# Merge phases of a graph network: eight PSUM banks and eight chosen tiles, sums three choices behind

### What is the reference?

```python
msg = x[src]
agg = jax.ops.segment_sum(msg, dst, num_segments=n_nodes)
deg = jax.ops.segment_sum(jnp.ones((src.shape[0], 1), x.dtype), dst, num_segments=n_nodes)
agg = agg / jnp.maximum(deg, 1.0)
return agg @ Wl.T + bl + x @ Wr.T
```

### What does the change do?

The rings of PSUM banks and of `same` grow from four to eight, and VectorE's sum of a step stands behind the choice three steps later instead of two.

```diff
+LAG = 3
...
-        same = s.sb("same", [P, 4, SPAN])
+        same = s.sb("same", [P, 8, SPAN])
...
-        ps = [s.ps(f"ps{a}", [P, 2, 256]) for a in range(4)]
+        ps = [s.ps(f"ps{a}", [P, 2, 256]) for a in range(8)]
...
             def choose(s, k, age):
-                if age >= 4:
-                    dve.wait_ge(product_made, s - 3)
-                nc.vector.tensor_scalar(same[:, k % 4, :], iota[:, :], path.local[:, ds(s, 1)], None,
+                if age >= 8:
+                    dve.wait_ge(product_made, s - 7)
+                nc.vector.tensor_scalar(same[:, k, :], iota[:, :], path.local[:, ds(s, 1)], None,
...
-                                               ps[k % 4][:, :, LEAD:LEAD + W], ALU.mult,
+                                               ps[k][:, :, LEAD:LEAD + W], ALU.mult,
...
             def body(s, k, age):
                 choose(s, k, age)
-                if age >= 2:
-                    add(s - 2, (k + 6) % 8, age - 2)
+                if age >= LAG:
+                    add(s - LAG, (k + 8 - LAG) % 8, age - LAG)
 
             over_steps(dve, body)
-            for s in (STEPS - 2, STEPS - 1):
+            for s in range(STEPS - LAG, STEPS):
                 add(s, s % 8, s)
...
                 pe.wait_ge(same_made, s + 1)
-                if s >= 4:
-                    pe.wait_ge(summed, s - 3)
+                if s >= 8:
+                    pe.wait_ge(summed, s - 7)
                 for h in range(2):
-                    last = nc.tensor.matmul(ps[k % 4][:, h, 0:LEAD + W], same[:, k % 4, h * P:(h + 1) * P],
+                    last = nc.tensor.matmul(ps[k][:, h, 0:LEAD + W], same[:, k, h * P:(h + 1) * P],
```

### Where does the old version spend its time?

One profiled execution on the slowest core, in us unless ns is written; L12 is line 12 of the kernel. 1 busy time (PEld: TensorE's weight loads), 2 busy tenths in 40 slices (PEclk: granted clock), 3 DMA queues, 4 the chain that ended last, 5 costly groups with the idle time before them and its releaser, 6 DMA issues. The chain is left out here.

```text
span 4044.1 us, 98756 instructions
## 1 busy us (share of the span) xinstructions
PE 3128.6 (77%) x21948; PEld 2592.3 (64%) x22044; DVE 2929.4 (72%) x8419; ACT 874.5 (22%) x1455; POOL 2429.3 (60%) x2442
## 2 busy tenths in 40 slices
PE   4888884888885766888878887677765888878675
PEld 2555553777775666777778887455554777763375
DVE  7777774888888976888879998111114888889697
ACT  0333331000004650000014443233330000003254
POOL 0577775777745766777737720677776777720163
PEclk7999997999998878999999999777786999999898
DMA  2444442666658983444457774566655444449696
GB/s 59 137 145 154 142 145 66 127 125 125 125 116 299 414 319 107 124 124 124 126 182 242 246 242 157 171 184 186 183 177 87 124 124 122 123 127 415 250 347 231
DMA packets 621760, 709.91 MB, mean 176 GB/s; under 512 B 127124, under 2 KB 482860, under 8 KB 621320
## 3 DMA queue, kind: packets, MB, share of 16 engines
q1 hardware_dynamic: 327240, 452.01, 33.2%
q10 hardware_dynamic: 218016, 199.54, 14.3%
q0 software_dynamic: 76128, 54.08, 8.9%
HBM read 340.20 MB, written 365.04 MB: 174 GB/s over the span
## 5 line engine op out<-in xcount | busy, mean ns | idle before, releaser
L921 PE MATMUL m_ps<-m_x,m_same 128*128 x9372 | 1406.0, 299 | 239.2 <-DVE m_same L883 89.8
L921 PEld LDWEIGHTS m_ps<-m_x,m_same 128*128 128x128 f32 x9372 | 1250.5, 200 | 395.0 <-issue 352.0
L892 DVE SCALAR_TENSOR_TENSOR m_sums<-m_sums,early_goes_on,m_ps 128x128 f32<-128x128 f32 (+1 forms) x2343 | 803.4, 343 | 207.3 <-PE m_ps L921 178.6
L883 DVE TENSOR_SCALAR m_same<-m_iota,early_local 128x256 f32<-128x256 f32 x2343 | 888.3, 379 | 26.2 <-PE m_ps L921 21.1
L867 POOL DMA_INDIRECT m_x<-z,early_src x782 | 740.5, 947 | 238.7 <-issue 158.2
L1449 POOL DMA_INDIRECT re_xg<-x,re_src x424 | 401.1, 946 | 310.4 <-DVE re_src L1457 181.4
L985 POOL DMA_INDIRECT recs<-g_rec,g_posidx x391 | 412.1, 1054 | 245.7 <-issue 130.4
L751 POOL DMA_INDIRECT sorted<-g_rec,so_place x391 | 383.9, 982 | 277.1 <-DVE so_place L699 161.3
L867 POOL DMA_INDIRECT m_x<-msg,early_message x391 | 370.5, 948 | 119.3 <-issue 61.0
L1472 DVE TENSOR_TENSOR re_m<-re_ps_o,re_weight 128x128 f32<-128x128 f32 x212 | 61.8, 292 | 479.4 <-PE re_ps_o L1505 447.4
L1760 POOL TENSOR_TENSOR fi_a<-fi_a,fi_xin 128x1024 f32<-128x1024 f32 (+1 forms) x49 | 118.2, 2414 | 330.0 <-DMA fi_xin<-x 268.9
(11 more groups left out here) (241 smaller groups left out, 5224.8 us busy)
## 6 DMA issues: line engine op xcount, KB each, us to landing
sums<-m_sums SPq DMA_DIRECT2D x782, 64.0 KB
sums<-m_sums ACTq DMA_DIRECT2D x780, 64.0 KB
sums<-m_sums SPq DMA_DIRECT2D x391, 65.0 KB
sums<-m_sums ACTq DMA_DIRECT2D x390, 65.0 KB
n_tin<-sums SPq DMA_DIRECT2D x48, 520.0 KB
so_xf<-in_x_dram SPq DMA_DIRECT2D x48, 512.0 KB
z<-so_zl SPq DMA_DIRECT2D x48, 512.0 KB
lin<-so_zl SPq DMA_DIRECT2D x48, 512.0 KB
```

The source lines that it names most:

```text
L883: nc.vector.tensor_scalar(same[:, k % 4, :], iota[:, :], path.local[:, ds(s, 1)], None, ALU.is_equal).then_inc(same_made, 1)
L892: nc.vector.scalar_tensor_tensor(sums[:, k, :, :], sums[:, (k + 7) % 8, :, :], path.goes_on[:, ds(s, 1)], ps[k % 4][:, :, LEAD:LEAD + W], ...
L921: last = nc.tensor.matmul(ps[k % 4][:, h, 0:LEAD + W], same[:, k % 4, h * P:(h + 1) * P], x[:, ds(at[s % AHEAD] * W, LEAD + W)], start=Tru ...
```

### How fast was the old version?

| | before |
|---|---|
| median of 3 runs (lowest, highest) | 4050.5 us (4042.45, 4052.34) |
| the profiled execution's own time | 4045.79 us |
| its span | 4044.1 us |
| PE busy | 3128.6 us (77%) |
| PEld busy | 2592.3 us (64%) |
| DVE busy | 2929.4 us (72%) |
| POOL busy | 2429.3 us (60%) |
| TensorE clock granted, mean | 0.907 |

### Did it help?

Run time went down by 1.2%.

| | before | after |
|---|---|---|
| median, four runs each (lowest, highest) | 4048.5 us (4042.5, 4052.3) | 4001.9 us (3990.0, 4007.0) |
| ratio, 95% interval | | 0.9879 (0.986, 0.9898) |
| the profiled execution's own time | 4045.8 us | 3990.0 us |
| its span | 4044.1 us | 3988.1 us |

The change gives 47 us by the medians; 100 us were forecast. The profiled execution is the fastest of its four runs, and its span is 56.0 us shorter.

What follows compares the result with a forecast made beforehand. VectorE was taken to bound the merge phases, plus its losses behind TensorE's gaps. Lag 0.55 us and rings 0.18 us a block over 147 blocks made 107 us, less 7 us for gathers: 100 us less, 3950 us, range 3900 to 4015.

Steps and rivals of the forecast that it cites:

- What bounds the phases: Merge phases: VectorE's two instructions, 9.6 us a block, plus some 1.4 us a block lost behind TensorE's gap, set the pace.
- The lag's own term: VectorE behind TensorE's gap: sums three choices behind give one more choice and sum to do meanwhile, about 0.55 us a block.
- The rings' term: VectorE before choices: eight tiles instead of four end the waits there, 0.18 us a block.
- the way to a slower kernel: TensorE waits for gathers stretched from 0.947 to 1.0 us, stalls return, 60 us more less overlap: 4080 us; slower 0.04.
- the deduction: Merge phases: 7 us taken off because steps come close to the gathers' pace, 500 us against 490 us a phase.

### Why the prediction had the direction and half the size

It forecast 100 us less, 3950 us, within 3900 to 4015 us; 47 us less were measured (4001.9 us). In what follows a choice is VectorE's writing of `same` for a step, a sum is its adding of the step's PSUM bank, a product is TensorE's work of the step, a block is 16 steps, and the gap is TensorE's pause in front of each block, where it loads sixteen edge numbers into registers.

The main cause of the gain is the longer lag, the sums standing three choices behind instead of two: alone, with rings of four kept, it took the kernel to 0.9847 of the time before, while the rings of eight alone took it to 1.001. The gain is half of the forecast because the rings were worth nothing and because the lag's own gain was partly lost, mainly by way of the store queues. Point by point:

- **What bounds the phases.** The prediction said that VectorE does, with what it loses behind TensorE's gap at every sixteenth step. The traces bear out the gap (in mean 1.08 us before, 1.21 us after) and the wait behind it, which moved with the lag and not with the rings: VectorE's waits for products were 178.6 us before, 172.9 us with the rings alone, 98.5 us with the lag alone and 95.8 us with both.
- **The lag's own term was the right size as a wait, not as a gain.** It said 0.55 us a block for 147 blocks, 81 us. VectorE's waits for products fell from 178.6 to 95.8 us, 83 us, and undisturbed blocks came to stand 10.0 us apart instead of 10.5 us. Of that, 49 to 62 us reached the time (ratios 0.9879 for the full change and 0.9847 for the lag alone, from separate sets of runs).
- **The rings' term failed.** It said that eight tiles end the waits before choices, 0.18 us a block or 26 us. They stayed: 137 times before, 150 after, 33.1 us of idle time instead of 26.2 us. The program's order would have told: the sum of step s - 4 stands ahead of the choice of step s on VectorE, at two behind as at three, and that sum has itself waited for the product that the ring of four asks for. (At four behind this no longer holds; the run at four behind had rings of eight.) These waits are the turns of VectorE's loop: all of them stand before the choice of a step whose number is a multiple of 8, and with a loop of 16 steps instead of 8 their number fell from 150 to 54, all at multiples of 16. The trace's words "<-PE m_ps" name the semaphore read there, not what the time went for. The timeline of VectorE after the change shows one turn, between a sum at 1572.32 us and a choice at 1572.82 us, 0.50 us later where 0.27 us is usual:

```profile
1572.32 0.35 DVE L895 SCALAR_TENSOR_TENSOR m_sums<-m_sums,early_goes_on,m_ps 128x128 f32<-128x128 f32 x1
1572.82 0.35 DVE L886 TENSOR_SCALAR m_same<-m_iota,early_local 128x256 f32<-128x256 f32 x1 [0.15 <-PE m_ps L924]
1573.21 0.35 DVE L895 SCALAR_TENSOR_TENSOR m_sums<-m_sums,early_goes_on,m_ps 128x128 f32<-128x128 f32 x1
```

- **The stores were left out of the sum.** The prediction had no term for the queues of SyncE and ScalarE, which store every sum out of a ring of eight. For two stores, which are four steps, SyncE's queue needs 2.40 us at its fastest, worked out from the distances of its stores (ScalarE's 2.26 us); that is 9.6 us a block, against blocks that now stand 10.0 us apart when all goes well. How far SyncE's queue falls behind is seen from the end of a sum to the issue of its store, worked out from the traces: the median is 0.47 us before the change, 0.85 us after it and 1.25 us with sums four behind, and 1%, 10% and 21% of its stores are over 2 us late. With only the row numbers loaded that each queue uses, half of them, it is 0.23 us with none over 2 us. In time, that edit took the kernel to 0.9752 with sums three behind, but only to 0.9963 with sums two behind. The longer lag is thus worth about 85 us where stores are cheap (give or take 11 us by the intervals), and 49 to 62 us where they are not. That is where the lag's missing part mainly went. VectorE's waits named for stores or for nothing rose from 10.0 to 25.4 us between the profiles before and after, but the rings alone, at the old lag, showed 22.7 us, so these rows by themselves would not carry it. Between the profiles of the full change and of the cheaper row numbers, such waits are 18 us shorter, the choices 24 us and the waits for products 9 us.
- **The gathers.** The prediction took 7 us off because the gathers might come to pace the steps, and named late gathers, stretched from 0.947 to 1.0 us each, as the way to a slower kernel. They were neither stretched (0.946 us in mean after the change) nor late: worked out from the edges' targets and the gathers' semaphores, only the first block of each phase waits for a gather; in all later blocks of the profiles before and after, the arrival is at least 4 us ahead, and over 20 us ahead in the last one. But VectorE's choices become longer beside the gathers, which the prediction had only as a fixed part of the busy time. Taking the choice's free length as 0.345 us, the excess over it is 81 us before, 84 us after, 105 us with sums four behind, 121 us with the loop of 16 steps and 60 us with the cheaper row numbers. That is where most of the loop's gain went: of some 52 us that these turns had cost by estimate (144 turns fewer, 0.23 + 0.13 us each), 36 us returned as longer choices and 12 us as longer waits for products. No run moved the gathers or took them away, so their part is read from where the long choices stand in time, and not from an experiment.

In sum, 107 us were forecast before the deduction. Of these, 26 us for the rings were never there; of the remaining 81 us for the lag, 49 to 62 us came. In the two profiled executions it reads so: 83 us shorter waits for products, less 15 us longer waits for stores or unnamed, 7 us before choices and 5 us of longer instructions, which leaves 56 us; the medians say 47 us. What stays open is why, with sums three behind, choices were held for less time when the row numbers of the stores became cheaper (at two behind they changed by 3 us only), and how much of the 40 us of that edit belongs to this and how much to the queues themselves.

### What carries over to other kernels?

Before a longer lead between two engines is priced, every queue that the pair feeds is to be priced at the new pace, its register loads included: here a queue that needs 9.6 us for a block of 10.0 us kept an estimated 23 to 36 us of a gain of 85 us. A wait that the trace puts down to a semaphore is first checked against the program's order; where that order already guarantees the event, more buffers cannot shorten the wait, and a wait that comes at a fixed number of steps may be the loop's turn. A row of waits that moves by 15 us between two profiles wants a second profile of the same order of work before it is explained. And busy time is not fixed: if an instruction has two durations in the trace, find out what sets them before it goes into a sum.

### What did the runs show of the hardware?

- A choice on VectorE (128x256 fp32 with `is_equal`) took longer when it started in one part of a GpSimd gather's time. Worked out from the trace after the change, by the choice's start after the start of the newest gather (which takes 0.947 us, every 1.25 us):

```
start after the gather's     choices   mean length     end after the gather's start
0.0 to 0.4 us                575       0.35 us         0.4 to 0.7 us
0.4 to 0.5 us                39        0.40 us         0.8 to 1.06 us
0.5 to 0.6 us                346       0.535 us        1.06 us
0.6 to 0.7 us                235       0.39 us         1.06 us
0.7 to 0.8 us                235       0.35 us         1.06 to 1.13 us
0.8 to 1.1 us                264       0.35 us         1.2 to 1.4 us
```

  The sums, which read PSUM and the sum before, kept their length (327 to 352 ns). The Trainium skill, "SBUF — State Buffer", section "SBUF: two separate sides", says that VectorE and GpSimd share one pair of ports as an exclusive lock: whichever of a GpSimd instruction and a VectorE instruction in a two-port mode (or, against a GpSimd instruction that reads SBUF, with two inputs in SBUF) starts first has it for the whole instruction, and the other blocks. The long choices fit that in part: they end 1.06 us after the gather's start, whenever they started between 0.5 and 0.7 us; but choices that start in the gather's first 0.4 us are not lengthened at all, so if it is this lock, it does not cover the whole of the gather's record. That the lock is the cause is not shown here.
- Row numbers are dear on a store queue. Instructions of the line that loads them, SyncE's and ScalarE's queues after the change (ns: lowest, median, highest):

```profile
L933 SPq FUSED_REGOPS  x2352: 147/152/178, 690.2 to 3572.7; - x196
...
L933 SPq TENSOR_LOAD <-early_out_row x588: 294/307/547, 689.7 to 3571.6; - x196
L933 ACTq TENSOR_LOAD <-early_out_row x585: 304/317/698, 689.7 to 3568.6; - x195
```

  and with two numbers in place of four, a stride of two apart:

```profile
L933 SPq FUSED_REGOPS  x1176: 150/152/178, 691.1 to 3528.2; - x196
...
L933 SPq TENSOR_LOAD <-early_out_row x588: 459/496/864, 690.4 to 3527.0; - x196
L933 ACTq TENSOR_LOAD <-early_out_row x585: 476/487/749, 690.4 to 3525.0; - x195
```

  Half as many register operations, but the load of two strided numbers takes 0.50 us where that of four adjacent ones takes 0.31 us, so about half of the saving is lost again: the fastest four steps of SyncE's queue fell from 2.40 us to between 2.1 and 2.2 us.
- A turn of VectorE's loop put 0.23 us in front of the next choice (from the start of the sum before to the start of the choice 0.50 us instead of 0.26 us, medians after the change) and 0.13 us more in front of the sum behind it (0.395 us instead of 0.265 us).
